# Nested attention on one core: heads read in pairs, one store per part, minima on three banks, the norm's offset added by TensorE

## The edit

- A store writes one part to all of its blocks of 128 rows at once: six stores instead of twelve. The order of the parts among the six blocks of rows changes to make that possible, and the store of the queries' last part moves from ACT's queue to SP's.
- The heads are read by pairs: four reads for the queries and four for the keys, each with a pair's columns; `negated` waits for its own pair.
- Negated scores use three banks in place of two, and 23 of them instead of 18 stand ahead of the wait for the maxima; the other nine are spread over the first five steps of the loop, and the second turn stands at step 5 instead of 8.
- DVE applies the norm's weight and scale in one instruction. Its offset is added by PE: twelve small matmuls of the offset column with the projections' weights, placed between mean and variance, start the banks in which the projections then accumulate. One `keep_warm` matmul there goes away.
- The first half of the spread scale has a signal of its own, so DVE no longer waits for the second half.

```diff
...
 NP = 2 * H1
 NQ = H1
 PAIR_BANK = (0, 2, 6)
+NEG_BANK = (2, 3, 6)
 NX = 4
 NLN = 4
 LN_BANK = 0
...
 ORDER = (4, 5, 6, 7, 0, 1, 2, 3, 8, 9, 10, 11, 12, 13, 14, 15)
 TB, ZB, AB, CD = (0, 1), (2, 3), (4, 5), (6, 7)
-Q_PARTS, K_PARTS = (0, 0, 1, 0, 1, 2), (0, 1, 0, 2, 1, 0)
+Q_PARTS, K_PARTS = (0, 0, 0, 1, 1, 2), (1, 0, 2, 0, 1, 0)
+Q_PLACES, K_PLACES = (slice(0, 3), slice(3, 5), slice(5, 6)), (slice(1, 6, 2), slice(0, 5, 4), slice(2, 3))
 BASE = 8
 LEVELS = [8, 16, 32]
...
         small_in = Signal("small_columns_in", 0)
         x_in_s, x_res = Signal("x_loaded", 16), Signal("x_for_residual", 16)
         y_out = Signal("y_stored", 16, 16)
-        ln_pe, ln_dve, ln_act = Signal("ln_pe", 3 * NLN - 3), Signal("ln_dve", 3 * NLN - 3), Signal("ln_act", 2 * NLN - 2)
+        ln_pe, ln_dve, ln_act = Signal("ln_pe", 3 * NLN - 2), Signal("ln_dve", 3 * NLN - 4), Signal("ln_act", 2 * NLN - 2)
         l0_pe, l0_dve, l0_act = Signal("ln0_pe", 3), Signal("ln0_dve", 3), Signal("ln0_act", 2)
         qkv_mm = Signal("qkv_mm", NT)
         tap0 = Signal("conv_tap0", NT)
...
         a_mm, a_dve, a_act = Signal("attn_proj_mm", 3), Signal("attn_split", 6), Signal("attn_v", 1)
         a_cast, b_cast = Signal("attn_cast", 4), Signal("b_cast", 4)
         a_wr = [Signal(f"a_part{i}_stored", 16 * (3 - i % 3)) for i in range(6)]
-        b_wr = [Signal(f"b_part{i}_stored", 16 * (3 - i % 3)) for i in range(6)]
+        b_wr = [Signal(f"b_part{i}_stored", 16) for i in range(6)]
         a_in = [[Signal(f"attn_spread_{l}{h}", 16) for h in range(2)] for l in "qk"]
         a_kx = Signal("a_k_copied", H1)
         a_s, a_m, a_e = Signal("a_scores", NP), Signal("a_min", NP), Signal("a_exp", NP)
...
         b_xn = Signal("nested_affine", 2)
         b_mm, b_dve, b_pool, b_v = Signal("b_proj_mm", 3), Signal("b_split", 6), Signal("b_vpad", 3), Signal("b_v_ready", 4)
-        b_dma = Signal("b_spread", 2 * 16)
+        b_heads = [Signal(f"b_heads{k}_spread", 2 * 16) for k in range(4)]
         b_s, b_m = Signal("b_scores", 32), Signal("b_min", 32)
         b_tr, b_row, b_rdma = Signal("b_max_turned", 2), Signal("b_max_row", 2), Signal("b_max_dma", 64)
         b_st, b_e, b_pv = Signal("b_scores_t", 32), Signal("b_exp", 32), Signal("b_pv", 16)
...
                 eng.wait_ge(b_cast.sem, b_cast.at(b, 2 * part + 2 - t))
             else:
                 eng.wait_ge(b_dve.sem, b_dve.at(b, 6 - t))
-            for i in range(6):
-                if (Q_PARTS, K_PARTS)[t][i] == part:
-                    eng.dma_start(nest_d[t, 128 * i:128 * i + 128, :], (qsp, ksp)[t][part]).then_inc(b_wr[3 * t + part].sem, 16)
+            eng.dma_start(nest_d[t, :, :].rearrange("(i r) z -> r i z", i=6)[:, (Q_PLACES, K_PLACES)[t][part], :],
+                          (qsp, ksp)[t][part].unsqueeze(1).broadcast_to([128, 3 - part, S])).then_inc(b_wr[3 * t + part].sem, 16)
         def attn_reads(eng, b, t):
...
             for part in range(3):
                 stored = b_wr[3 * t + part]
                 eng.wait_ge(stored.sem, stored.at(b, stored.per))
-            eng.dma_start((QHrow, KHrow)[t][0:96, :], nest_d[t, :, :].rearrange("(x g) z -> x (g z)", g=8)).then_inc(b_dma.sem, 16)
+            for k in range(4):
+                eng.dma_start((QHrow, KHrow)[t][0:96, 1024 * k:1024 * k + 1024],
+                              nest_d[t, :, :].rearrange("(x g) z -> x (g z)", g=8)[:, 1024 * k:1024 * k + 1024]
+                              ).then_inc(b_heads[k].sem, 16)
         @block.sync
...
                 nested_store(sp, b, 1, 0)
                 nested_store(sp, b, 0, 0)
                 nested_store(sp, b, 1, 1)
+                nested_store(sp, b, 0, 2)
                 nested_reads(sp, b, 0)
                 for g in range(2):
                     if follow:
...
                     for t in range(4):
                         mm = pe.matmul(ps[LN_BANK + 1 - k][:, 128 * t:128 * t + 128],
                                        sd[:, k, t:t + 1].broadcast_to([128, 128]), w("ident"), start=True, stop=True)
-                mm.then_inc(ln_pe.sem, 1)
+                    mm.then_inc(ln_pe.sem, 1)
             def layer_norm(b, i):
                 mean(b, i)
...
                 pe.matmul(ps[4][:, :], w("wo"), att, start=True, stop=True).then_inc(a_wo.sem, 1)
                 pe.wait_ge(xr.sem, xr.at(b, 3))
-                layer_norm(b, 3)
+                mean(b, 3)
+                for e in range(NX):
+                    m = D >> e
+                    for k, name in enumerate(("kw", "qw")):
+                        pe.matmul(ps[2 + k][:, 128 * e:128 * e + 128], w(name, p1=m),
+                                  w("nb", p1=m).broadcast_to([m, 128]), start=(e == 0), stop=False)
+                    pe.matmul(ps[4][:, 128 * e:128 * e + 128], w("nb", p1=m).broadcast_to([m, 128]),
+                              w("vw", p1=m), start=(e == 0), stop=False)
+                variance(b, 3)
+                keep_warm(1)
+                spread_scale(b, 3)
                 pe.wait_ge(b_xn.sem, b_xn.at(b, 1))
                 for k, name in enumerate(("kw", "qw")):
                     for e in range(NX):
                         m = D >> e
                         mm = pe.matmul(ps[2 + k][:, 128 * e:128 * e + 128], w(name, p1=m),
-                                       xn[0:m, 128 * e:128 * e + 128], start=True, stop=True)
+                                       xn[0:m, 128 * e:128 * e + 128], start=False, stop=(e == NX - 1))
                     mm.then_inc(b_mm.sem, 1)
                 for e in range(NX):
                     m = D >> e
                     mm = pe.matmul(ps[4][:, 128 * e:128 * e + 128], xn[0:m, 128 * e:128 * e + 128],
-                                   w("vw", p1=m), start=True, stop=True)
+                                   w("vw", p1=m), start=False, stop=(e == NX - 1))
                 mm.then_inc(b_mm.sem, 1)
                 keep_warm(10)
                 if follow:
                     pe.wait_ge(l_ok.sem, l_ok.at(b * NC + NC + 3, 1))
-                pe.wait_ge(b_dma.sem, b_dma.at(b, 2 * 16))
                 pe.wait_ge(b_dve.sem, b_dve.at(b, 6))
                 pe.wait_ge(b_v.sem, b_v.at(b, 4))
                 def negated(i):
                     h, q = i // 4, i % 4
-                    if i >= 2:
-                        pe.wait_ge(b_m.sem, b_m.at(b, i - 1))
-                    pe.matmul(ps[2 + i % 2][:, :], QH[0:96, h, 128 * q:128 * q + 128], KH[0:96, h, :],
+                    if i % 8 == 0:
+                        pe.wait_ge(b_heads[i // 8].sem, b_heads[i // 8].at(b, 32))
+                    if i >= 3:
+                        pe.wait_ge(b_m.sem, b_m.at(b, i - 2))
+                    pe.matmul(ps[NEG_BANK[i % 3]][:, :], QH[0:96, h, 128 * q:128 * q + 128], KH[0:96, h, :],
                               start=True, stop=True).then_inc(b_s.sem, 1)
                 def turn(g):
...
                     pe.transpose(ps[7][0:16, 128 * g:128 * g + 128], mq[:, 16 * g:16 * g + 16],
                                  w("ident")).then_inc(b_tr.sem, 1)
-                for i in range(16):
+                for i in range(19):
                     negated(i)
-                negated(16)
                 turn(0)
-                negated(17)
+                for i in range(19, 23):
+                    negated(i)
                 pe.wait_ge(b_rdma.sem, b_rdma.at(b, 32))
                 pe.wait_ge(b_pool.sem, b_pool.at(b, 3))
...
                     pe.matmul(nested_bank(i), KH[0:97, h, 128 * k:128 * k + 128], QH[0:97, h, :],
                               start=True, stop=True).then_inc(b_st.sem, 1)
-                    if i < 7:
-                        negated(18 + 2 * i)
-                    if i < 7:
-                        negated(19 + 2 * i)
-                    if i == 8:
+                    if i < 5:
+                        negated(23 + 2 * i)
+                    if i < 4:
+                        negated(24 + 2 * i)
+                    if i == 5:
                         turn(1)
                     if i == 24 and follow:
                         start_inverse(n0 + NC, 0)
...
                 casts(b, b_dve, b_cast)
                 nested_store(sc, b, 0, 1)
                 nested_store(sc, b, 1, 2)
-                nested_store(sc, b, 0, 2)
                 nested_reads(sc, b, 1)
                 def max_row(g):
...
                 if follow:
                     first_keys(b + 1, 0, 1)
                 ve.wait_ge(ln_pe.sem, ln_pe.at(b, 9))
-                ve.tensor_tensor(xn[:, :], xc[:, :], ps[LN_BANK + 1][:, :], ALU.mult).then_inc(ln_dve.sem, 1)
-                ve.wait_ge(ln_dve.sem, ln_dve.at(b, 9))
-                ve.tensor_scalar(xn[:, :], xn[:, :], w("nw"), w("nb"), ALU.mult, ALU.add).then_inc(b_xn.sem, 1)
+                ve.scalar_tensor_tensor(xn[:, :], xc[:, :], w("nw"), ps[LN_BANK + 1][:, :], ALU.mult, ALU.mult).then_inc(b_xn.sem, 1)
                 scale = float(D) ** -0.5
```

(3 more changed lines are left out.)

## What the kernel has to compute

```python
def _L1_ffn_ref(x, ...):
    e_cnt, h = 4, 8                          # four groups of 128 tokens, eight heads
    for e in range(e_cnt):
        xe = x[:, e * n:(e + 1) * n, :]
        xn = _layernorm(xe, norm_w, norm_b)  # (xe - mean) * rsqrt(var + eps) * norm_w + norm_b
        m = d // 2 ** e                      # 128, 64, 32, 16 channels
        xm = xn[..., :m]
        qs.append(einsum('bnm,dm->bnd', xm, q_w[:, :m]) + q_b)   # the same for k and v
    ...
    attn = softmax(einsum('bhqd,bhkd->bhqk', q, k) * scale, axis=-1)
    attn_out = einsum('bhqk,bhkd->bhqd', attn, v)
    ...                                      # projection by o_w[:m, :m], bias, residual
```

## Where the time went without the edit

| | |
|---|---|
| time, median of 3 runs | 3280.2 us (3275.74 to 3281.2) |
| the profiled execution's own time | 3268.35 us |
| its span | 3266.5 us |
| mean granted TensorE clock | 0.907 of full speed |
| busy: PE, DVE, ACT, POOL | 2725.6, 1828.1, 1427.1, 647.8 us |
| chain that ended last, by engine | PE 67%, DVE 17%, DMA 5%, issue 5%, ACT 3%, SP queue 2% |

### One profiled run, no edit

The page is one execution under the profiler, slowest core; times in us unless marked ns, Lnnn a source line. Parts: engine busy times, 40 slices in busy tenths (PEclk is TensorE's granted clock), DMA queues, the critical chain, the costliest instruction groups (busy, mean ns, idle before and its releaser), DMA issues.

```text
span 3266.5 us, 91164 instructions
## 1 busy us (share of the span) xinstructions
PE 2725.6 (83%) x39796; PEld 1432.6 (44%) x39796; DVE 1828.1 (56%) x3413; ACT 1427.1 (44%) x3099; POOL 647.8 (20%) x700
## 2 busy tenths in 40 slices
PE   3478888898878988789887888878988798887887
PEld 1365324742256412664136632365324652256412
DVE  4445665466654666537655366545675456654364
ACT  1244454435444364344734436334454335444262
POOL 0121221312112211212213122121221212112210
PEclk8699988998899988989979999799898999899997
DMA  3211222012220123201331022211222012220111
GB/s 101 62 22 50 44 72 55 15 49 48 76 50 13 49 50 77 55 5 53 66 84 30 13 78 70 54 22 50 42 75 55 15 50 48 75 47 14 49 43 42
DMA packets 243101, 161.00 MB, mean 49 GB/s; under 512 B 178440, under 2 KB 223752, under 8 KB 234256
## 3 DMA queue, kind: packets, MB, share of 16 engines
q1 hardware_dynamic: 226704, 134.19, 16.4%
q10 hardware_dynamic: 16000, 20.98, 2.8%
HBM read 107.85 MB, written 47.50 MB: 48 GB/s over the span
## 4 chain that ended last, share of the span: by engine, by line
PE 67%; DVE 17%; DMA 5%; issue 5%; ACT 3%; SPq 2%; POOL 0%; ACTq 0%; DVEq 0%
PE bank L973 7%; PE bank L679 6%; PE bank L1035 4%; PE bank L961 4%; PE bank L698 4%; PE bank L907 4%; PE bank L571 4%; PE bank L898 3%; PE bank L899 3%; PE bank L635 3%; PE bank L1014 3%; PE bank L1049 2%; PE bank L694 2%; PE bank L665 2%; DMA arenaA<-heads_scratch 2%
## 5 line engine op out<-in xcount | busy, mean ns | idle before, releaser
L1293 ACT ACTIVATE arenaB<-bank,arenaB 128x512 f32<-128x512 f32 x512 | 346.9, 685 | 137.2 <-DVE arenaB L1714 130.7
L1714 DVE TENSOR_REDUCE arenaB<-bank 128x2 f32<-128x1024 f32 x256 | 311.4, 1222 | 152.9 <-PE bank L961 152.9
L1500 DVE TENSOR_TENSOR arenaB<-bank,W 128x256 f32<-128x256 f32 x384 | 159.8, 422 | 341.3 <-PE bank L679 335.6
L679 PE MATMUL bank<-arenaB 64*64 64x64 f32 x6144 | 250.0, 235 | 68.1 <-DVE arenaA L1544 51.2
L1445 DVE SCALAR_TENSOR_TENSOR arenaA<-bank,W,arenaA 128x511 f32<-128x511 f32 (+2 forms) x384 | 286.3, 747 | 22.6 <-ACT arenaA L1130 4.4
L973 PE MATMUL bank<-arenaB 128*1 128x512 f32 x1024 | 271.4, 624 | 22.3 <-DVE arenaB L1719 22.3
L698 PE MATMUL bank<-arenaB 64*64 64x64 f32 x6144 | 247.3, 233 | 33.2 <-DVE arenaB L1500 16.2
L1901 POOL TENSOR_TENSOR arenaB<-arenaB,arenaA 128x512 f32<-128x512 f32 x120 | 152.0, 1272 | 617.5 <-DMA arenaA<-comb_scratch 376.5
L571 PE MATMUL bank<-W 128*128 128x512 f32 x548 | 273.8, 639 | 0.0
L1143 ACT ACTIVATE arenaB<-bank 128x256 f32<-128x256 f32 x384 | 146.8, 385 | 270.7 <-PE bank L698 222.2
L679 PEld LDWEIGHTS bank<-arenaB 64*64 64x64 f32 x6144 | 223.6, 148 | 92.2 <-DVE arenaA L1544 59.0
(11 more groups left out here) (234 smaller groups left out, 5037.9 us busy)
## 6 DMA issues: line engine op xcount, KB each, us to landing
arenaA<-comb_scratch SPq DMA_DIRECT2D x24, 1280.0 KB, 9.2
l_scratch<-arenaB SPq DMA_DIRECT2D x32, 512.0 KB, 2.6
arenaB<-gamma_scratch SPq DMA_DIRECT2D x16, 640.0 KB, 7.9
arenaB<-eg_scratch SPq DMA_DIRECT2D x32, 256.0 KB, 10.0
A<-l_scratch SPq DMA_DIRECT2D x512, 4.0 KB, 1.7
arenaB<-x_scratch SPq DMA_DIRECT2D x512, 4.0 KB
arenaA<-eg_scratch SPq DMA_DIRECT2D x16, 512.0 KB, 7.5
heads_scratch<-arenaB SPq DMA_DIRECT2D x64, 128.0 KB, 2.0
```

The lines of the kernel that those rows point to most:

```text
L679: mm = pe.matmul(cell(bank, res_half(e, g), q), L[c][s, q, :], T[s, q, :], start=True, stop=True)
L1293: ex = sc.activation(Ering[i % 8], ps[PAIR_BANK[p % 3] + t][:, :], ACT.Exp, bias=mcol[:, i % 8:i % 8 + 1], scale=-1.0, accum_out=zcol[:, i ...
L1500: ve.tensor_tensor(Wm[:, 4 * g:4 * g + 4, :], group(bank, g).rearrange("a (q t) -> a q t", q=4), mask, ALU.mult).then_inc(w_ev.sem, 1)
L1714: ve.tensor_reduce(mcol[:, 2 * (p % 4):2 * (p % 4) + 2], both(bank), AX, ALU.min).then_inc(a_m.sem, 1)
```

## Measured

Change in run time: -0.81%.

| | before | after |
|---|---|---|
| time, median of 7 runs | 3280.2 us (3264.89 to 3283.07) | 3252.5 us (3230.8 to 3262.43) |
| ratio | | 0.9919 (95%: 0.9890 to 0.9948) |
| the profiled execution's own time | 3268.35 us | 3262.43 us |
| its span, mean granted clock | 3266.5 us, 0.907 | 3260.6 us, 0.914 |

The kernel is 27.7 us (0.8%) faster.

A forecast was written before the change was run, and what follows sets the result against it. In the nested stage TensorE's order, VectorE's minima and one memory round trip take turns on the chain; 1.5 + 2.0 - 0.3, about 3.2 us for each of eight sequences, 25 us, slightly reduced, gave 3258 us, range 3238 to 3275.

The forecast's parts named there:

- Third bank: Nested stage's minima: VectorE already runs without gaps at 0.65 us each, so a third bank brings nothing in itself.
- Minima ahead of the wait: Wait for the maxima: five minima, 3.3 us, fill VectorE's idle time; 2.0 us counted, first turn 0.3 us later.
- Reads by pairs: Behind the idle matmuls: the first pair of heads lands before they end, removing most of 1.48 us; gain 1.5 us.
- Norm: Mean to projections: added matmuls delay variance 1.5 us; half the spread (1.0) and one vector instruction (0.56) leave; balance 0 us.
- The rival that the added matmuls pay by keeping TensorE fast: Projections and idle matmuls: without added matmuls, time rises 15 us or more, to 3268 us or above; no chance given.
- The forecast's way to the slower side: Nested stage: low clock makes added matmuls cost 6 us, not 3, and eats the minima's gain; 3292 us; slower 0.10.

## Afterwards

### Why the total held, though three of its terms were wrong

The forecast was 3258 us (3238 to 3275), from 1.5 us per sequence for the reads, 2.0 - 0.3 us for five minima moved ahead, and nothing for the third bank and for the norm. Measured were 3252.5 us.

**The main cause of the outcome is the third bank for the negated scores.** Put alone into the kernel before, it took 32.5 us off (ratio 0.9902, 0.9878 to 0.9925), more than the whole change (27.7 us); the changed kernel with two banks again was 18 us slower. Before, TensorE could write the next negated scores only when the minimum two places earlier had ended. While TensorE ran at 2.4 GHz (granted clock 1.00) that was no limit: the first four minima of the stretch stood 0.60 us apart. At 1.2 GHz (granted clock 0.51 in the 9.1 us that followed) a matmul of 0.62 us came between, and two minima took 1.39 us. With a third bank the matmul is done in time at either level: sixteen minima take 9.67 us, 0.60 each, though the granted clock was 0.50 in the last 7.5 us of them.

The larger part of the gain lies behind these minima, from the first transposed scores to the last weighted sum: 24.4 us of it in the eight sequences of the traces, beside 9.9 us up to the point where TensorE turns the first sixteen minima into a row. The fourteen minima that are interleaved there gain in pace too, and their stretch fell from 13.4 to 10.4 us in the sequence shown; but its clock also rose sooner (granted 0.73 for 0.57), so that the first pair of weighted sums took 1.01 us instead of 1.91. Why it rose sooner is not shown by a run of its own.

**Third bank: the failed step.** The prediction said that VectorE "already runs without gaps there, so a third bank brings nothing in itself". It took 0.65 us per minimum, from busy time over count, for VectorE's own pace. Records of VectorE overlap: each minimum is 0.68 us long, and where its input lies ready the next begins 0.60 us after it. So a row without gaps, at 0.65 to 0.69 us per instruction, was a row of small waits. The chain of waits of before (what set the end, followed back from release to release) had the sign: it went from minimum to matmul to minimum (0.70 us and 0.62 us by turns), which it would not do if VectorE alone set the pace. The Trainium skill, "Perfetto Trace Analysis", section "Per-engine timelines", says that VectorE's record ends only with the acknowledged write, while the next instruction may begin to fetch its operands when the first has finished executing; by that, records may overlap, and the trace agrees with 0.68 us long and 0.60 us apart.

**Minima ahead of the wait: the second failed step.** The prediction gave 2.0 us per sequence to five minima moved into VectorE's idle time in the wait for the maxima, less 0.3 us as the first sixteen minima are turned into a row one matmul later. With the old order alone put back (eighteen negated scores ahead of that wait, not 23) the kernel took 3247.8 us, no more than the changed kernel's 3252.5 us. The idle time was filled as forecast (VectorE busy 13.55 of 14.00 us), and the turn of the second sixteen came 3.5 us sooner; but the time behind it grew by 4.5 us. Weighted sums that had run beside the minima now follow them, the first of them at the low clock, 1.82 and 1.37 us instead of 1.01. The prediction named both effects, and took off too little for them. That run kept three banks. On two banks the move shows no gain either: in the third and fourth sequences, where TensorE's ten idle matmuls (whose result nobody reads) took about 11 us in both kernels, the way from the first negated scores to the last weighted sum is 49.4 and 49.3 us in the changed kernel with two banks, and 49.4 us both times in the kernel before.

**Reads by pairs: right.** Forecast 1.5 us per sequence, 12 us. With one read for all queries and one for all keys put back alone the kernel was 11.5 us slower, and the wait behind the idle matmuls came back on the chain of waits.

**Norm: half right, and the term that hurt.** The forecast was a balance: 1.5 us more from the mean to the variance for twelve added matmuls, 1.56 us less behind it, as half of the spread (the matmuls that spread the norm's scale over the channels) and one VectorE instruction leave the chain. The first half came out (4.1 instead of 2.7 us, in seven of eight sequences). The second came out where TensorE kept its clock: from the spread to the first projection two sequences took 1.94 us instead of 3.4. In the other six the spread, all of which stands ahead of the projections in TensorE's order, met a lowered clock, and that took most of it back (2.6 to 3.4 us; in the seventh sequence the granted clock was 0.56 instead of 1.00, and the spread took 3.19 instead of 2.02 us). The forecast had priced the spread at the upper clock only. In the four traced kernels with the added matmuls it met the low clock in 24 of 32 sequences, in the four without in 3 of 32. With the norm alone put back the kernel took 3227.5 us, 25 us less than as changed. In the traces 10.6 us of this lie in the nested stage, the attention that was changed. The other part lies outside, where the program is the same: 2622, 2614, 2611 and 2611 us in the four kernels with the added matmuls, 2593 to 2602 us in the four without. This is one execution of each, and its cause stays open. Giving TensorE's stream as many instructions in another place brought 6 us of it, too little and too much to decide whether the place of the instructions matters. The low clock and the pauses told of below explain little of the 26 us between the changed kernel and the one with the norm put back: outside the stage time times (1 - granted clock) is 177 and 173 us, and those pauses sum to 86 and 81 us.

So it was luck that the time came out 5.5 us from the forecast of 3258 us: what the bank brought (32.5 us, forecast 0) covered what the moved minima did not bring (forecast 13.6 us net) and what the norm cost (25 us, forecast 0). The sum of these parts with the reads (-32.5 - 11.5 + 25 = -19 us) agrees with the measured -27.7 us only within their uncertainties of some 10 us each, and the parts are not independent: with the 18 us that the bank is worth in the changed kernel the sum would be -4.5 us. One reason is read from the traces: the idle matmuls ran at the upper clock throughout in none of eight sequences before, in two as changed and in six with two banks put back, and in that last kernel this gave back 13 of the 23.5 us that the minima, the row of maxima and the loop cost. The rival that the added matmuls pay by keeping TensorE fast is refuted: without them the time fell, and the span times (1 - granted clock) is 3223.7 x 0.082 = 264 us, with them 3260.6 x 0.086 = 280 us.

The forecast's way to the slower side, added matmuls at the low clock, came about in one sequence of eight; in the other seven they ran at the full clock and took 3.06 us (forecast 3.0), and in five of them the spread that followed met the low one.

### What to carry to other kernels

A row of back-to-back records is no proof that an engine sets the pace: compare the distance of its starts with the shortest distance that the same instruction shows anywhere in the trace. Where two engines pass banks to and fro, count the banks for the slower of the partner's clocks, not for the faster. Where VectorE's part of a chain is taken away, TensorE's own order is what is left, and it has to be priced at both clocks: here the same way took 1.94 us at the upper one and up to 3.4 us where the clock fell.

### What the runs showed of the hardware

- **Starts closer than records are long.** VectorE's minima of 128x512 are 0.68 us long each and start 0.60 us apart when their input is ready.
- **TensorE pauses at fixed places of its stream.** Numbering TensorE's instructions (weight loads and matmuls with their waits) in order of time, 43 of the 110 pauses of over 1 us in the trace of before stand at numbers that leave the same remainder when divided by 256; the changed kernel has 45 of 110, at the same remainder. They show where 64x64 matmuls follow each other closely, as here in before, with nothing that the profile could name as awaited:

```profile
1365.93 0.32 PE L790 MATMUL bank<-arenaB,arenaA 64*64 64x64 f32 x4
1368.18 0.62 PE L790 MATMUL bank<-arenaB,arenaA 64*64 64x64 f32 x26 [1.92 <-issue]
```

  Outside the nested stage those over 1 us sum to 66 us before and 69 us after, and all pauses at such numbers, short ones too, to 81 and 86 us. The Trainium skill, "Advanced Engine Details and Errata", section "ISA Cache", has instruction cache lines of 256 instructions; the spacing agrees, and that the pauses are refills of it is not shown here.
- **A faster engine uncovers a queue.** In the two sequences of the changed kernel where the idle matmuls ran at full speed (8.85 us instead of 11.2 to 11.6), the row of maxima waited for the queue of stores instead: it was the next sequence's scratch, issued behind the reads, that landed late, and sixteen small reads had to be issued before the row. The way from turn to transposed scores was 5.7 to 5.9 us there, 3.4 to 3.6 us in the others:

```profile
866.83 7.79 DMA l_scratch<-arenaB
...
874.64 0.32 SPq L466
...
882.30 1.42 DMA max_scratch<-mrow
...
885.27 0.61 PE bank L1065
```
